# Splitting x on VectorE in one cast and one subtraction of 2048 columns instead of two halves around the split of h

## What was changed

The first five units are split as before. From unit 5 on VectorE makes one cast and one subtraction of 2048 columns for each x, where it made two of each of 1024 columns, and it does both behind the split of h, where one half came before the wait for h and one after. TensorE then waits once for the whole x of a unit, where it waited for each half, and the load into a slot waits for the one subtraction. The weights stay last in their step. (`n` is renamed `c` in the weights' part, which does the same as before.)

```diff
+HALVED = 5
...
+        def whole_splits(unit):
+
+            return unit + HALVES * (HALVED - 2) - HALVED + 1
...
-                        sp.wait_ge(x_split, HALVES * (unit - X_SLOTS - 1))
+                        raw = unit - X_SLOTS
+                        halved = first and k + LOAD_LEAD - X_SLOTS < HALVED
+                        sp.wait_ge(x_split, HALVES * (raw - 1) if halved else whole_splits(raw))
...
-            def split_x(unit, slot, half):
+            def split_half(unit, slot, half):
                 cols = half_cols(half)
                 dve.tensor_copy(x_hi[:, slot, cols], x_raw[:, slot, cols]).then_inc(x_hi_done, 1)
                 x_low(unit, slot, half)
+
+            def split_x(unit, slot):
+                dve.tensor_copy(x_hi[:, slot, :], x_raw[:, slot, :]).then_inc(x_hi_done, 1)
+                dve.wait_ge(x_hi_done, whole_splits(unit))
+                dve.tensor_tensor(x_lo[:, slot, :], x_raw[:, slot, :], x_hi[:, slot, :].bitcast(F32),
+                                  ALU.subtract).then_inc(x_split, 1)
...
-                    if not (last and n >= U_BODY):
-                        unit = U_BODY * g + n
+                    halved = first and n < HALVED
+                    if halved:
                         dve.wait_ge(x_loaded[n % X_SLOTS], DMA * x_fill(g, n))
-                        if not (first and n < X_SLOTS):
-                            dve.wait_ge(layer1_done, unit - X_SLOTS + 1)
-                        split_x(unit, n % X_SLOTS, 0)
+                        if n >= X_SLOTS:
+                            dve.wait_ge(layer1_done, n - X_SLOTS + 1)
+                        split_half(n, n % X_SLOTS, 0)
...
-                    if not (last and n >= U_BODY) and not (first and k == 1):
-                        split_x(U_BODY * g + n, n % X_SLOTS, 1)
+                    if halved and k != 1:
+                        split_half(n, n % X_SLOTS, 1)
+                    if not halved and not (last and n >= U_BODY):
+                        unit = U_BODY * g + n
+                        dve.wait_ge(x_loaded[n % X_SLOTS], DMA * x_fill(g, n))
+                        dve.wait_ge(layer1_done, unit - X_SLOTS + 1)
+                        split_x(unit, n % X_SLOTS)
...
-                    if j % (J // HALVES) == 0:
+                    if halved and j % (J // HALVES) == 0:
                         pe.wait_ge(x_split, HALVES * (unit - 2) + j // (J // HALVES) + 1)
+                    elif j == 0:
+                        pe.wait_ge(x_split, whole_splits(unit))
```

More of the change, by code:

```diff
@@ L344, in body @@
                                 k + 1 - U_BODY + CAST_H if last else -1)
-                    if not (last and n >= U_BODY) and not (first and k == 1):
-                        split_x(U_BODY * g + n, n % X_SLOTS, 1)
+                    if halved and k != 1:
[5 more added lines that the diff above has]
+                        split_x(unit, n % X_SLOTS)
                     if k % Q == 1 and not (last and k > Q):
[L349 to L353, removed]
+                        c = k // Q + 1
+                        slot = c % W_SLOTS
+                        channel = CH_PER_BODY * g + c
+                        fill = g + 1 if c == 1 else g + c // W_SLOTS
                         split_weights(channel, slot, fill,
-                                      None if first and n < W_SLOTS else J * Q * (channel - W_SLOTS + 1))
+                                      None if first and c < W_SLOTS else J * Q * (channel - W_SLOTS + 1))
                     if first and k == 1:
-                        split_x(k + SPLIT_LEAD, (k + SPLIT_LEAD) % X_SLOTS, 1)
+                        split_half(n, n % X_SLOTS, 1)
             first_norms()
@@ L374, in _, with layer1 @@
         def _(pe):
-            def layer1(unit, k, channel, w_slot, free):
+            def layer1(unit, k, channel, w_slot, free, halved):
                 if k % Q == 0:
@@ L463, in body @@
                         unit = U_BODY * g + n
-                        layer1(unit, n, CH_PER_BODY * g + n // Q, n // Q % W_SLOTS, 2 * (unit - H_SLOTS + 1))
+                        layer1(unit, n, CH_PER_BODY * g + n // Q, n // Q % W_SLOTS, 2 * (unit - H_SLOTS + 1),
+                               first and n < HALVED)
                     layer2(U_BODY * g + k, k, k // Q, last and k == U_BODY - 1)
```

## What the kernel has to compute

```python
h = jnp.einsum('bdc,cid->bci', x, W1) + b1[None]
h = (h - m1[None]) * (g1[None] * jax.lax.rsqrt(v1 + EPS)[None]) + be1[None]
h = jax.nn.relu(h)
y = jnp.einsum('bci,cdi->bcd', h, W2) + b2[None]
y = (y - m2[None]) * (g2[None] * jax.lax.rsqrt(v2 + EPS)[None]) + be2[None]
w = jax.nn.sigmoid(jnp.transpose(y, (0, 2, 1)))
```

## The kernel as it stood

| what | value |
|---|---|
| median of 3 runs | 1405.06 us (1404.69 to 1406.58) |
| the profiled execution | 1406.83 us, its span 1405.0 us |
| PE busy | 1400.1 us (100%) |
| DVE (VectorE) busy | 1221.0 us (87%), 1415 instructions |
| ACT (ScalarE) busy | 1062.6 us (76%) |
| DMA moved | 571.43 MB, mean 407 GB/s |
| cast `w_hi` of 1024 columns, L263 | 687 ns, 63 times |
| subtraction `w_lo` of 1024 columns, L265 | 1225 ns, 63 times |
| PE's waits in the whole span | 0.8 us and 0.5 us, both at the start |
| DVE's waits for ScalarE's `h_raw` (L327) | 143.9 us in 186 waits |

### One profiled run, no edit

The page is one execution under the profiler, slowest core; times in us unless marked ns, Lnnn a source line. Parts: engine busy times, 40 slices in busy tenths (PEclk is TensorE's granted clock), DMA queues, the critical chain, the costliest instruction groups (busy, mean ns, idle before and its releaser), DMA issues.

```text
span 1405.0 us, 25667 instructions
## 1 busy us (share of the span) xinstructions
PE 1400.1 (100%) x6151; PEld 1154.4 (82%) x6151; DVE 1221.0 (87%) x1415; ACT 1062.6 (76%) x1547; POOL 531.5 (38%) x1000
## 2 busy tenths in 40 slices
PE   9999999999999999999999999999999999999998
PEld 6888888888888888888888888888888888888887
DVE  7988898888888988889888888898888988888885
ACT  7777777777777777777777777777777777777777
POOL 3633424434334243342443434424334243343430
PEclk9999999999999999999999999999999999999999
DMA  9999999999999999999999999999999999999996
GB/s 382 420 423 424 421 417 408 410 406 406 417 404 409 412 404 410 415 405 409 411 414 406 406 413 404 416 412 407 412 404 413 413 404 411 408 412 412 406 409 275
DMA packets 121867, 571.43 MB, mean 407 GB/s; under 512 B 13552, under 2 KB 13824, under 8 KB 89472
## 3 DMA queue, kind: packets, MB, share of 16 engines
q1 hardware_dynamic: 121680, 571.01, 100.6%
q10 hardware_dynamic: 144, 0.26, 0.1%
q0 software_dynamic: 32, 0.03, 0.0%
HBM read 302.81 MB, written 268.44 MB: 407 GB/s over the span
## 4 chain that ended last, share of the span: by engine, by line
PE 99%; ACT 0%; DMA 0%; issue 0%; ACTq 0%
PE h_psum L386 16%; PE h_psum L388 16%; PE h_psum L387 16%; PE y_psum L444 16%; PE y_psum L442 16%; PE y_psum L443 16%; PE h_psum L396 0%; ACT y_out L505 0%; DMA lead_head<-lead_w 0%; PE y_psum L420 0%; PE y_psum L424 0%; PE h_psum L404 0%; PE h_psum L411 0%; PE h_psum L405 0%; PE y_psum L428 0%
## 5 line engine op out<-in xcount | busy, mean ns | idle before, releaser
L505 ACT ACTIVATE y_out<-y_psum,norm_now 128x512 f32<-128x512 f32 x1024 | 712.5, 788 | 0.0
L312 DVE TENSOR_TENSOR x_lo<-x_raw,x_hi 128x1024 fp32r<-128x1024 f32 x508 | 622.5, 1226 | 17.6
L482 ACT ACTIVATE h_hi<-h_psum,norm_now 128x512 fp32r<-128x512 f32 x254 | 198.2, 780 | 332.2 <-PE h_psum L388 324.9
L444 PE MATMUL y_psum<-h_hi,w_lo 128*128 128x512 f32 x1020 | 396.7, 389 | 0.0
L443 PE MATMUL y_psum<-h_lo,w_hi 128*128 128x512 f32 x1020 | 396.7, 389 | 0.0
L442 PE MATMUL y_psum<-h_hi,w_hi 128*128 128x512 f32 x1020 | 396.7, 389 | 0.0
L386 PE MATMUL h_psum<-x_hi,w_hi 128*128 128x512 f32 x1016 | 395.3, 389 | 0.0
L387 PE MATMUL h_psum<-x_lo,w_hi 128*128 128x512 f32 x1016 | 395.2, 389 | 0.0
L388 PE MATMUL h_psum<-x_hi,w_lo 128*128 128x512 f32 x1016 | 395.2, 389 | 0.0
L317 DVE CAST x_hi<-x_raw 128x1024 fp32r<-128x1024 f32 x506 | 347.5, 687 | 0.0
L232 POOL TENSOR_TENSOR norm_now<-par_now,rinv 128x5 f32<-128x5 f32 x62 | 36.4, 588 | 735.6 <-ACT y_out L505 735.5
(11 more groups left out here) (62 smaller groups left out, 398.9 us busy)
## 6 DMA issues: line engine op xcount, KB each, us to landing
out<-y_out SPq DMA_DIRECT2D x508, 512.0 KB, 8.4
x_raw<-x SPq DMA_DIRECT2D x253, 1024.0 KB, 10.9
w_raw<-weights SPq DMA_DIRECT2D x63, 512.0 KB, 11.0
lead_raw<-lead_narrow SPq DMA_DIRECT2D x9, 256.0 KB, 5.5
out<-y_out SPq DMA_DIRECT2D x7, 256.0 KB, 2.1
x_raw<-lead_wide SPq DMA_DIRECT2D x2, 512.0 KB, 7.4
par<-params SPq DMA_DIRECT2D x1, 775.0 KB, 15.4
lead_head<-lead_w ACTq DMA_DIRECT2D x1, 256.0 KB, 4.1
```

The source lines that it names most:

```text
L312: dve.tensor_tensor(x_lo[:, slot, cols], x_raw[:, slot, cols], x_hi[:, slot, cols].bitcast(F32), ALU.subtract).then_inc(x_split, 1)
L444: pe.matmul(acc, wl, hh[:, cols], start=False, stop=True)\
L482: act.activation(to[:, slot, :], h_psum[:, slot, :], ACT_FN.Relu, **norm(0, w_slot)).then_inc(h_done, parts)
L505: act.activation(y_out[:, slot, chunk(j)][:, cols], y_bank(j, n)[:, cols], ACT_FN.Sigmoid, **norm(1 + j, w_slot)).then_inc(y_done, 1)
```

## Timing with the edit

About level: a run takes 0.4% more time than it did.

The changed kernel takes 1410.35 us (median of 5 runs, 1409.84 to 1412.08), the kernel before 1405.06 us: 5.3 us or 0.4% slower, a ratio of 1.004 with a 95% interval of 1.003 to 1.0051. The profiled execution took 1410.35 us, its span is 1408.5 us. (The profiled execution of before took 1406.83 us, 1.8 us above its median, so the two spans differ by only 3.5 us.)

What follows compares the result with a forecast made beforehand. TensorE was taken as the bound; 0.12 + 0.61 + 1.24 + 2.21 + 0.72 + 1.23 put the weights at T + 6.13 us (T: h_raw ready), before layer 1 at T + 6.20. Forecast 1405.1 us, between 1404.0 and 1408.0.

Steps and rivals of the forecast that it cites:

- TensorE bounds the kernel, and fewer instructions on VectorE bring nothing: Whole kernel: TensorE holds 99% of the chain that ended last; the two VectorE instructions saved per x are worth nothing.
- The durations of the large instructions: VectorE's split of x: a cast of 2048 columns should take 1.21 us, a subtraction about 2.30 us.
- The tight place: One step in four, where the weights' pair follows x: ready at T + 6.13 us, layer 1 at T + 6.20.
- The margin is about 0.1 us. It should just hold.: At the step with the weights' pair: new weights ready about 0.1 us before the layer 1 that uses them.
- A weight load that starts a little late is partly absorbed: TensorE's weight loads: loads run ahead of matmuls, so the stream loses less than a load's lateness.
- The case that the prediction went by: The load at 28.75, in the profile before: it came 0.38 us late and the stream lost less than that.
- The rival that the prediction named: Large instructions or hand-over cost 0.25 us extra; TensorE waits some 0.12 at about 63 channel changes: 1412.6 us; slower, chance 0.16.
- Later loads of x cost nothing: Loads of x are issued slightly later, but TensorE never waited for one; no size given.

## Looking back

### Why the prediction was wrong

- **The main cause.** Splitting x whole and behind h made the new channel's weights the last thing ready before layer 1. They still came 0.06 us in time, but TensorE's wait for them stood first of three, and its sequencer worked out the other two thresholds only after it. The weight load started 0.22 us behind the end of the weights' subtraction and so 0.16 us late, as did 61 loads in all, for about 0.09 us each. With the wait for the weights moved behind the other two, and nothing else altered, the kernel took 1404.97 us instead of 1410.35, where the kernel before took 1404.73 us beside it. With the waits left as they were and the weights split one step earlier it took 1405.0.
- **TensorE bounds the kernel, and fewer instructions on VectorE bring nothing: right.** VectorE's busy time fell from 1221.0 to 1164.2 us, and no version was faster than the kernel before, which took 1404.73 us beside the experiments.
- **The durations of the large instructions: right.** A cast of 1.21 us and a subtraction of about 2.30 us were forecast; they measured 1.22 and 2.29.
- **The tight place: right.** It was named as the one step in four where the weights follow, ready at 6.13 us behind h_raw with the load due at 6.20. They were ready at 6.15 (702.57 - 696.42), with the load due at 6.21 (702.63). The margin by the forecast's own sum was 0.07 us and was rounded up to 0.1.
- **The failed step: "The margin is about 0.1 us. It should just hold."** The sum of the step's instructions ended with the end of the weights' subtraction and set the start of the load against it with no term for the hand-over between them. That term is 0.22 us in the changed kernel, more than the margin of 0.06. It depends on the place of the wait: at most 0.06 us with the weights' wait last, when its threshold had been ready for about 1.8 us. The trace of the kernel before has a short hand-over too, near the start: a subtraction for x ends at 28.70 and the load that waited for it starts at 28.75. But that load stood behind a single wait for x, not behind a wait with two more after it, so it could not have given the term.
- **"A weight load that starts a little late is partly absorbed": right in kind, too large in my use.** In the changed kernel 0.16 us late cost 0.09. With both halves split behind h, which took 1425.23 us, 0.44 us late cost 0.33. TensorE swallowed 0.07 to 0.11 us each time, not the lot. The case that the prediction went by says the same, as told below the list.
- **The rival that the prediction named was the right one, in one of its two halves.** It said that the large instructions or the hand-over could cost 0.25 us more than the sum, for 0.12 us at each of 63 changes of channel and 1412.6 us. The hand-over was it, at 0.22 us, not the instructions. The loss was 0.09 us at 61 changes and the time 1410.35 us. A chance of 0.16 for slower was far too low for a margin smaller than the hand-over.
- **Later loads of x cost nothing: right.** With the weights a step earlier and the x loads still behind the whole split, the kernel took 1405.0 us.

The load that the prediction went by, for what lateness costs, started at 28.75 in the kernel before. These are rows around it:

```profile
27.47 1.23 DVE L312 TENSOR_TENSOR x_lo<-x_raw,x_hi 128x1024 fp32r<-128x1024 f32 x1
...
28.18 0.19 PEld L388 LDWEIGHTS h_psum<-x_hi,w_lo 128*128 128x128 f32 x1
28.40 0.39 PE L388 MATMUL h_psum<-x_hi,w_lo 128*128 128x512 f32 x1
...
29.09 0.40 PE L387 MATMUL h_psum<-x_lo,w_hi 128*128 128x512 f32 x1
```

The 0.38 us that the prediction calls late is the idle time before the load. The load at 28.75 was due at 28.41, so it was 0.34 late. The matmuls of 28.40 and 29.09 stand 0.69 apart where two paces are 0.45, so 0.24 us was lost and 0.10 absorbed.

That TensorE's sequencer is the place fits the Trainium skill, "Perfetto Trace Analysis", section "Sequencer Loop": the sequencer pushes engine instructions into a queue where they wait for their semaphores, and carries out control instructions itself. The trace agrees as far as it shows them: in the changed kernel the two threshold sums started at 702.6 and 702.7, behind the weights' end at 702.57. With the weights' wait last the same two started at 696.2 and 696.3, over 3 us before the weights' end at 699.64. That the wait for the weights holds the sequencer is read from these times; no row shows the wait itself. The Trainium skill, "Perfetto Trace Analysis", says under "Sequencer-only Instruction (DRAIN, etc)" that the profile reports only the execution of such an instruction and not its semaphore wait. The trace agrees in that the 61 late loads are put down to "issue" (12.6 us) and not to the weights.

How the 0.22 us divides between signal, the two sums of 36 ns and the waits themselves wasn't taken apart.

### What to carry to other kernels

When work moves behind an event, add up what is ready last against the moment at which its reader starts, and add the hand-over as a term of its own, from a row with the same kind of wait: here it was 0.22 us behind a first wait of three and at most 0.06 us behind a last one. Where thresholds are worked out while the kernel runs, as here, put the wait that ends last at the end of the row of waits, so that the sums for all of them are done while it is still open. A repeated step with a margin below its hand-over is a likely loss, and freeing a busy engine that isn't the bound paid nothing here to set against it.

### What the runs showed of the hardware that was not expected

GpSimd's small instructions grew longer when VectorE's grew larger: its busy time rose from 531.5 us to 705.0 us with the same 1000 instructions. With x still in halves but both behind h it was 529.8 us, so the new order alone doesn't do it. With whole instructions the order matters too: it was 619.0 us with x split ahead of the wait for h, and 785.2 us with the weights split one step earlier. One pair of rows of the changed kernel's timeline:

```profile
692.97 2.29 DVE L330 TENSOR_TENSOR x_lo<-x_raw,x_hi 128x2048 fp32r<-128x2048 f32 x1
693.05 2.26 POOL L231 TENSOR_TENSOR veps<-veps,consts 128x5 f32<-128x5 f32 x1
```

A GpSimd instruction of 5 columns, of a kind that takes 0.20 us where VectorE leaves it alone, starts just after the subtraction and ends at 695.31, 0.05 us behind its end at 695.26. The Trainium skill, "SBUF — State Buffer", section "Who interferes with whom", says that a VectorE instruction with two inputs in SBUF contends with a GpSimd instruction that reads SBUF. This pair of rows agrees. The cast, which reads only one tensor, holds GpSimd off as well:

```profile
697.37 1.06 POOL L236 TENSOR_TENSOR fix<-fix,consts 128x5 f32<-128x5 f32 x1
```

This instruction ends at 698.43, 0.06 us behind the end of the cast that started at 697.15 and took 1.22 us. None of this cost time here: with the weights' wait last GpSimd was busy for 704.6 us, and the kernel took 1404.97 us.
